# Window rows of a column in adjacent partitions, and the last mix loads shared by two queues, in a convolution and attention kernel

**Profile.** How to read it: one execution, slowest core, us unless ns; L and a number is a source line. 1 busy time by engine, 2 the same in 40 slices (tenths; PEclk the granted TensorE clock), 3 DMA queues, 4 the chain that set the end, 5 groups by cost and what they waited for, 6 DMA issues and landing times. The chain is left out here.

```text
span 876.9 us, 14115 instructions; the slowest of 8 cores (864.4 to 876.9 us)
## 1 busy us (share of the span) xinstructions
PE 664.7 (76%) x5312; PEld 521.6 (59%) x5312; DVE 564.1 (64%) x757; ACT 512.0 (58%) x1086; POOL 325.1 (37%) x305
## 2 busy tenths in 40 slices
PE   4987989946964966963834582379649999999997
PEld 3976868835852531311413581168538888888886
DVE  3365445459960687999999961379915555555554
ACT  2654545544522686887886984646336465564653
POOL 5420000000000577898897600800315354353443
PEclk9997989977996987996985897579969999999999
DMA  8968853424769030070000037676799200100101
GB/s 189 301 164 222 252 191 121 154 85 128 248 179 199 17 84 1 1 128 0 1 0 0 1 73 174 189 197 226 220 203 213 60 19 16 32 16 17 33 16 32
DMA packets 60861, 96.50 MB, mean 110 GB/s; under 512 B 8184, under 2 KB 44073, under 8 KB 60553
## 3 DMA queue, kind: packets, MB, share of 16 engines
q1 hardware_dynamic: 55883, 88.71, 37.6%
q0 software_dynamic: 1248, 3.65, 1.6%
q10 hardware_dynamic: 3662, 3.24, 1.3%
HBM read 60.36 MB, written 35.22 MB: 109 GB/s over the span
## 5 line engine op out<-in xcount | busy, mean ns | idle before, releaser
L1990 POOL TENSOR_TENSOR hidden_part<-hidden_whole,hidden_part 128x448 fp32r<-128x448 f32 x84 | 94.0, 1153 | 136.3 <-ACT hidden_part L1969 136.2
L274 PE MATMUL omni_ps<-conv_windows,conv_bands 114*56 114x112 f32 x1536 | 83.8, 267 | 31.2 <-DVE conv_windows L1081 29.9
L274 PEld LDWEIGHTS omni_ps<-conv_windows,conv_bands 114*56 114x56 f32 x1536 | 77.0, 133 | 40.4 <-issue 25.5
L1879 PE MATMUL f_out_ps<-hidden_part,ffn_wv_parts 128*128 128x448 f32 (+1 forms) x420 | 90.7, 370 | 0.7 <-POOL hidden_part L1990 0.7
L274 PEld LDWEIGHTS dw_ps<-conv_windows,conv_bands 116*56 116x56 f32 x1536 | 75.3, 133 | 10.1 <-ACT conv_out L890 7.5
L274 PE MATMUL dw_ps<-conv_windows,conv_bands 116*56 116x112 f32 (+1 forms) x1536 | 80.6, 264 | 0.7 <-DMA conv_windows<-x_pointwise 0.7
L1879 PEld LDWEIGHTS f_out_ps<-hidden_part,ffn_wv_parts 128*128 128x128 f32 (+1 forms) x420 | 72.3, 177 | 14.2 <-POOL hidden_part L1990 5.7
L2025 DVE TENSOR_SCALAR hidden_whole<-f_hid_ps 128x448 f32<-128x448 f32 x84 | 52.2, 622 | 32.1 <-POOL hidden_part L1990 19.3
L1136 ACT ACTIVATE conv_out<-omni_ps 120x224 f32<-120x224 f32 x96 | 29.3, 378 | 64.1 <-PE omni_ps L274 45.3
L1420 PE MATMUL proj_ps<-mixT_low,kvr_weights_low 128*128 128x448 f32 x84 | 42.7, 592 | 28.3 <-ACT k_all L1484 27.0
L1033 POOL MEMSET omni_zero<- 128x1 f32 x2 | 0.2, 98 | 172.1 <-POOLq L708 130.9
(11 more groups left out here) (208 smaller groups left out, 1596.4 us busy)
## 6 DMA issues: line engine op xcount, KB each, us to landing
conv_windows<-x_pointwise SPq DMA_DIRECT2D x44, 208.0 KB
conv_windows<-y_gelu SPq DMA_DIRECT2D x28, 288.0 KB
conv_windows<-tok SPq DMA_DIRECT2D x24, 288.0 KB
ffn_tok<-tok SPq DMA_DIRECT2D x4, 1344.0 KB, 21.1
y_gelu<-conv_out SPq DMA_DIRECT2D x11, 448.0 KB
att_mix<-conv_out SPq DMA_DIRECT2D x11, 448.0 KB
ffn_mix<-conv_out SPq DMA_DIRECT2D x11, 448.0 KB
mix_low_and_ends<-att_mix SPq DMA_DIRECT2D x16, 224.0 KB, 5.9
```

The lines of the kernel that those rows point to most:

```text
L274: mm = pe.matmul(bank[half * HALF:half * HALF + TP, :, :, lo:hi], bands[0:ROWS[k], at:at + TP], windows[0:ROWS[k], :, half * SETS + q // S ...
L1879: return pe.matmul(bank, rounded(w), rounded(x), start=start, stop=stop)
L1990: pool.tensor_tensor(rounded(kk[n % 2][1][:, h, :]), whole[h % KW], kk[n % 2][0][:, h, :], ALU.subtract).then_inc(kl_ready, 1)
```

**Starting point.**

| what | value |
|---|---|
| time, median of 3 runs | 876.57 us (875.18 to 908.88) |
| the profiled execution's own time | 878.67 us |
| span in that profile, slowest core (all: 864.4 to 876.9) | 876.9 us |
| busy: TensorE matmul / weight load | 664.7 us (76%) / 521.6 us (59%) |
| busy: VectorE / ScalarE / GpSimd | 564.1 (64%) / 512.0 (58%) / 325.1 us (37%) |
| DMA | 60861 packets, 96.50 MB, mean 110 GB/s |
| window loads of 13x13, SyncE queue | 44 issues of 208.0 KB |
| window loads of the 5x5 stages, SyncE queue | 28 and 24 issues of 288.0 KB |

**Task.**

```python
def _L0_conv_ref(x, ...):                       # x: (16, 192, 56, 56) f32
    y = jnp.einsum('bchw,oc->bohw', x, pw_w)
    x_pw = bn(y, pw_g, pw_b, pw_m, pw_v) + x
    out = bn(dwconv(x_pw, dwk_w), ...)          # depthwise 13x13
    out = out + bn(x_pw * dw1_w.reshape(1, -1, 1, 1), ...)
    return jax.nn.gelu(out, approximate=False)

def _omni(x, a, w1, w3, w5):                    # depthwise 1x1, 3x3, 5x5 and x itself, summed
    return a[0] * x + a[1] * _dw(x, w1) + a[2] * _dw(x, w3) + a[3] * _dw(x, w5)

def _block(x, ...):
    xs = _ln(tok, ln1_g, ln1_b)
    xi = _omni(xs..., att_alpha, att_w1, att_w3, att_w5)
    ...                                         # k, v, sr of xi; two wkv scans
    tok = tok + gamma1 * att_out
    xf = _ln(tok, ln2_g, ln2_b)
    xi = _omni(xf..., ffn_alpha, ffn_w1, ffn_w3, ffn_w5)
    kk = jnp.square(jax.nn.relu(xf2 @ ffn_wk.T))
    ffn_out = jax.nn.sigmoid(xf2 @ ffn_wr.T) * (kk @ ffn_wv.T)
    tok = tok + gamma2 * ffn_out
```

**Change tried.** Two things are changed. In all three depthwise stages a window's partition was `6 * col + a` (5x5) or `9 * (col // 2) + 2 * a + col % 2` (13x13), and is now `4 * col + a`, without unused partitions; the 13x13 load of a row is one transfer of 26 columns instead of two of 13, and the matmuls contract over 104 and 78 rows instead of 116 and 114. The constants `select13` and `select5` follow. At the end of both 5x5 stages the loads of the last group's mix are issued by SyncE (row 0) and ScalarE (row 1), each after its wait for the last store, instead of all by SyncE.

```diff
-def load_pairs(eng, tile, plane, image, first, count, signal):
-    for src, dst in pairs_of(tile, plane, image, first, count):
+def load_pairs(eng, tile, plane, image, first, count, signal, rows=range(2)):
+    for src, dst in pairs_of(tile, plane, image, first, count, rows):
         eng.dma_start(dst, src).then_inc(signal, 16)
...
     for a in rows:
         ahead = (a < TR // 2) == plane.turned
-        for x in range(SIDE[k]):
-            at = SIDE[k] * a + x
-            eng.dma_start(tile[at:at + PITCH[k] * (kw // SIDE[k] - 1) + 1:PITCH[k]].rearrange("p s h b c i -> p s (h b c i)"),
-                          dram(plane.t, plane.at(x - k // 2, (a + 2) % TR, 0, first) + (1 if ahead else 0),
-                               [[SIDE[k] * plane.col, kw // SIDE[k]], [TW * plane.col, NT], [1, plane.B * count * SL]])
-                          ).then_inc(signal, 16)
+        eng.dma_start(tile[a:a + TR * (kw - 1) + 1:TR].rearrange("p s h b c i -> p s (h b c i)"),
+                      dram(plane.t, plane.at(-(k // 2), (a + 2) % TR, 0, first) + (1 if ahead else 0),
+                           [[plane.col, kw], [TW * plane.col, NT], [1, plane.B * count * SL]])
+                      ).then_inc(signal, 16)
...
-SIDE = {5: 1, 13: 2}
-PITCH = {5: 6, 13: 9}
-LOADS = {5: 16 * TR, 13: 16 * TR * 2}
+LOADS = 16 * TR
...
-ROWS5 = PITCH[5] * band(5)[0]
+ROWS5 = TR * band(5)[0]
...
-ROWS = {13: 116, 5: ROWS5 + 2 * EDGES}
+ROWS = {13: TR * band(13)[0], 5: ROWS5 + 2 * EDGES}
...
-            for u in range(OUTS):
-                sp.wait_ge(stored[u], STORES * (GROUPS // OUTS))
-            behind(sp, GROUPS - 1)
+            sp.wait_ge(stored[(GROUPS - 1) % OUTS], STORES * (GROUPS // OUTS))
+            behind(sp, GROUPS - 1, [0])
...
             store_tiles(act, dst, out[(GROUPS - 1) % OUTS], (GROUPS - 1) * GC, stored[(GROUPS - 1) % OUTS], [1])
+            act.wait_ge(stored[(GROUPS - 1) % OUTS], STORES * (GROUPS // OUTS))
+            behind(act, GROUPS - 1, [1])
...
-                select13[:, K13 * a + d, w, PITCH[13] * (col // 2) + 2 * a + col % 2] = 1
+                select13[:, K13 * a + d, w, TR * col + a] = 1
...
-                select5[:, 2 * (K5 * a + d), w, PITCH[5] * col + a] = 1
+                select5[:, 2 * (K5 * a + d), w, TR * col + a] = 1
```

More of the change, by code:

```diff
@@ L771, in _ @@
             sp.wait_ge(sums_stored, 16)
-            sp.wait_ge(norm_loaded, AHEAD * (LOADS[5] + 16))
+            sp.wait_ge(norm_loaded, AHEAD * (LOADS + 16))
             for u in range(OUTS):
@@ L780, in _ @@
                 if g:
-                    pe.wait_ge(loaded[g % WINDOWS], LOADS[13] * (g // WINDOWS + (g % WINDOWS > 0)))
+                    pe.wait_ge(loaded[g % WINDOWS], LOADS * (g // WINDOWS + (g % WINDOWS > 0)))
                 if g:
@@ L798, in _ @@
                     if unit == 0:
-                        pe.wait_ge(over.loaded, LOADS[13])
+                        pe.wait_ge(over.loaded, LOADS)
                     if unit >= NB:
@@ L1047, in _ @@
             dve.memset(sums[:].rearrange("p s h b c i -> p (s h b c i)"), 0.0).then_inc(step, 1)
-            dve.wait_ge(sums_loaded, LOADS[5])
+            dve.wait_ge(sums_loaded, LOADS)
             s1, s2 = [sums[:, :, 0, :, n].rearrange("p s b i -> p (s b) i") for n in range(2)]
@@ L1072, in _ @@
                     there = g % WINDOWS < ahead
-                    dve.wait_ge(in_loaded[g % WINDOWS], LOADS[5] * (g // WINDOWS + 1 - there) + 16 * (not there))
+                    dve.wait_ge(in_loaded[g % WINDOWS], LOADS * (g // WINDOWS + 1 - there) + 16 * (not there))
                 for n in range(PARTS):
@@ L1172, in __init__, with load @@
         self.ends_loaded = m.sem("mix_ends_loaded")
-    def load(self, eng, g):
+    def load(self, eng, g, rows=range(2)):
         first = g * GC
         if first < self.low:
-            load_pairs(eng, self.tile[:, 0][:, :, first:first + GC, :], self.mix, 0, first, GC, self.low_loaded)
+            load_pairs(eng, self.tile[:, 0][:, :, first:first + GC, :], self.mix, 0, first, GC, self.low_loaded, rows)
         else:
@@ L1181, in load @@
                 at = image * (C - self.low) + first - self.low
-                load_pairs(eng, self.tile[:, 1][:, :, at:at + GC, :], self.mix, image, first, GC, self.ends_loaded)
+                load_pairs(eng, self.tile[:, 1][:, :, at:at + GC, :], self.mix, image, first, GC, self.ends_loaded, rows)
 class MixOfFeedForward:
@@ L1191, in __init__, with load @@
         self.loaded = m.sem("ffn_mix_of_first_image_loaded")
-    def load(self, eng, g):
-        load_pairs(eng, self.tile[:, :, g * GC:(g + 1) * GC, :], self.mix, 0, g * GC, GC, self.loaded)
+    def load(self, eng, g, rows=range(2)):
+        load_pairs(eng, self.tile[:, :, g * GC:(g + 1) * GC, :], self.mix, 0, g * GC, GC, self.loaded, rows)
 def attention(nc, B, keep, first_mix, mix, y, sy, tok, sums_dst):
```

**Forecast.** It took window loads, the 13x13 matmuls' pace and VectorE in the second 5x5 stage as bounds; -1.0 + 2 - 0.4 - 0.8 = -0.2 gave 876.4 us, range 868 to 889.

**Outcome.** Change in run time: +6.0%.

The kernel became slower: 931.77 us median (922.52 to 939.87) against 876.09 us (875.18 to 908.88), a ratio of 1.0604 with a 95% interval of 1.0437 to 1.077. The ratio leaves out slow executions, such as the one of 908.88 us before the change, and keeps two of the four after it, but each of the four after took longer than any of the four before. The profiled execution took 934.76 us; its slowest core has a span of 933.0 us.

The account below looks back on a forecast made before the run.

Parts of the forecast that it names:

- sum of four small terms: Window loads and last mix loads: -1.0 + 2 - 0.4 - 0.8 = -0.2 us, so about 876.4 us.
- The step that failed: 13x13 stage: fewer contracted rows do not shorten a matmul of the same 112 columns; no time was put on it.
- The named way to a slower end: Second 5x5 stage: crowded writes make the three windows' 36 us half as long again, 18 us more, 895 us in all.
- a loss of 2 for the second stage: Second 5x5 stage's window loads: closer partitions, with bytes and number of transfers unchanged, cost a small loss of 2 us.
- The gain of 1.0 us: Start of the 13x13 stage: two ScalarE issues instead of four gain at most 1.8 us, taken as 1.0.
- The gain of 1.2 us: Ends of both 5x5 stages: fewer SyncE issues save about 0.8 us in the first and 0.4 in the second.

**Why the prediction was wrong.**

It forecast no change, 876.4 us, by a sum of four small terms; the time was 931.77. The step that failed is that fewer contracted rows do not shorten a matmul of the same columns, taken as if rows could therefore not change its time at all: the sum has no term for the 5x5 matmuls and follows their stages by window loads and VectorE alone. On the slowest core these matmuls took 395 ns each instead of 267, 148.0 us instead of 83.8, and TensorE became the limit of both stages. The sentence is true at a given clock: the 13x13 matmuls have the same median of 258 ns over 104 rows as over 116, and a piece of 64 5x5 matmuls takes 3.28 us over 78 rows too, once a core has the full clock. The Trainium skill, "TensorE: Matmul & The Clock Gate", section "Why this matters for your kernels", has a matmul over 32 rows take as long as one over 128; the two pairs of numbers before it agree.

What the sum had no term for is the clock itself. **The main cause of the measured time is that the 5x5 matmuls contract over 78 rows instead of 114, and over 78 rows TensorE stays at 1.2 GHz for long stretches of both 5x5 stages.** With only that count put to 112 in the new kernel, by rows that add zeros, the kernel took 877.17 us, 0.9977 times the time before; with only that count cut to 78 in the old kernel the time rose to 1.0433 times. Layout and loads were new in the first and old in the second, so the cause follows the count of rows and not them.

Its size can be followed on the slowest core of each kernel. At the low clock 64 matmuls, with four that build banded weights, take 8.2 us where VectorE delivers their input in 4.5, so TensorE becomes the limit. The first 5x5 stage's matmuls last from 206.59 to 294.34 us, 87.8 us instead of 53.2; the second's last from 602.65 to 690.43, 87.8 instead of 58.5. That is 63.9 us more. Of this 7.0 come back behind the stages: between the last 5x5 matmul and the next stage's first, TensorE is idle for 13.84 and 10.81 us, before 16.87 and 14.81. The span grew by 56.1 us. Where a core gets the full clock during a stage, it pays less: core 0 had it within 7 us of the start of the first stage, and ended at 875.7 us. The slowest core sets the time, so the worst case of eight counts in every execution.

The named way to a slower end was the wrong one. It was that writes into adjacent partitions would crowd each other and make the first three windows of the second 5x5 stage land late, worth 18 us. With the new layout and 112 rows VectorE waits for windows in both stages 6.1 us on average over the cores (3.4 to 10.5), before 5.1 (3.5 to 6.2): a difference within the scatter of the cores, where the sum had put a loss of 2 for the second stage. At 78 rows VectorE does wait longer, 9.6 to 22.2 us, but up to 20.6 us in the old layout with 78 rows too. A window's buffer is loaded again only when TensorE has done with it, so with slower matmuls the later loads start later too.

The gain of 1.0 us that the sum put at the start of the 13x13 stage did not come. The first matmul came at 76.4 us on average in the new kernel with 112 rows, before at 75.6, and just before it TensorE waited 4.2 us for the window instead of 0.8: two issues instead of four end earlier, but the window does not land earlier. Whether the larger transfers or the closer partitions hold it up was not settled. The gain of 1.2 us behind the two 5x5 stages was not seen either. With nothing but the last mix loads shared by two queues in the old kernel, the way from the last 5x5 matmul to the next stage's first took some 0.8 us more behind the first stage and 0.8 us less behind the second, both within the scatter of the cores, and the ratio was 0.9996 (0.9977 to 1.0016).

The new kernel with 112 rows also shows what the change would have been worth without the clock: 0.9977 times the time before, about 2 us, at the edge of what was measured.

**What to carry to other kernels.**

Before cutting the rows that a matmul contracts over, ask whether TensorE's clock hangs on them: rows that only add zeros cost no time in this kernel and kept the full clock. When a profile shows a stage's clock near full, write into the forecast what would have to stay the same for that, the shape of the matmuls included, and not only the gaps between them. And when cores that do the same work end far apart, read the clock of each core first; the page of one core hides that another is untouched.

**What the runs showed of the hardware that was not expected.**

A TensorE that is busy without a gap can stay at 1.2 GHz: in the second 5x5 stage of the kernel after it was busy for 87.34 of 88 us at a granted clock of 0.50, while the same instructions over 112 rows had 0.91 in that stage. The Trainium skill, "TensorE: Matmul & The Clock Gate", section "What's actually happening", lets the gate follow how busy the engine has lately been, and has it open under sustained activity. The busy time of this trace does not agree with that when it is read as time without gaps; here the measurement decides, and the contracted rows count as well. It was not the values of the added rows: in the second stage they held zeros in the weights and in the windows, as GpSimd clears the windows whole and their loads write only the first 78 rows. Row counts between 78 and 112 were not tried in the 5x5 stages; the 13x13 stage of the kernel after, over 104 rows, had a clock of 0.95 to 0.98 on the eight cores from 75 to 182 us. Nor was it tried whether the number of rows decides or which rows are in use.

At 78 rows the moment at which the clock rises differs from core to core and from stage to stage, as the timeline of core 0 of the kernel after in the first stage shows; core 2 never got there.

```profile
206.38 4.00 PE L269 MATMUL omni_ps<-conv_windows,conv_bands 78*56 78x112 f32 x64
210.31 1.20 PE L239 MATMUL omni_band_ps<-att_taps,att_select 128*128 128x512 f32 x4
211.43 3.28 PE L269 MATMUL omni_ps<-conv_windows,conv_bands 78*56 78x112 f32 x64
```

It then stayed up under the same 78 rows, 3.28 us a piece, until near the end of the stage, where TensorE waits 0.6 and 1.3 us for VectorE ahead of its last pieces and the last took 5.12 us. In its second 5x5 stage the same core ran its first four pieces of 64 at the low clock, 6.23 us each, before the clock rose. What decides the moment was not settled.
